# Decoder layer: a window's attention output four slots later, and the first norm's epsilon and negated mean on GpSimd

## The diff under test

Slots of the windows 0 to 3: the output product goes from 18, 30, 42, 54 to 22, 34, 46, 58, the residual from 20, 32, 44, 56 to 23, 35, 47, 59. On TensorE the output stands before the scores of its slot, and `add_state` moves from the front of its slot to the end. On VectorE `row_max` goes ahead of `residual1`. Every gather is now in the slot behind its transpose. The addition of epsilon and the negation of the mean leave VectorE: GpSimd adds epsilon in an operation of its own and negates in the product that it made before. Mean and variance lie in two places, used by turns.

```diff
 def out_slot(w):
-    return window_slot(w) + 4
+    return window_slot(w) + 8
 def residual_slot(w):
-    return window_slot(w) + 6
+    return window_slot(w) + 9
 def gather_slot(n):
-    at = EC * (n + 1)
-    return at + (2 if at in [residual_slot(w) for w in range(TT)] else 1)
+    return EC * (n + 1) + 1
...
-        mv1 = sb("mv1", [P, 2])
+        mv1 = sb("mv1", [P, 2, 2])
-        neg_mean1 = sb("neg_mean1", [P, 1])
...
             def root1(w):
-                pool.wait_ge(ln1_step, 4 * w + 4)
+                pool.wait_ge(ln1_step, 2 * w + 2)
+                nc.gpsimd.tensor_scalar(ve1[:], mv1[:, w % 2, 1:2], LN_EPS, None, ALU.add).then_inc(rs1_done, 1)
+                if w:
+                    pool.wait_ge(x1_done, w)
+                pool.wait_ge(rs1_done, 2 * w + 1)
                 nc.gpsimd.tensor_tensor(rs1[:], ve1[:], neg_half[:, 0:1], ALU.pow).then_inc(rs1_done, 1)
-                pool.wait_ge(rs1_done, w + 1)
-                nc.gpsimd.tensor_tensor(nm1[:], neg_mean1[:], rs1[:], ALU.mult).then_inc(nm1_done, 1)
+                pool.wait_ge(rs1_done, 2 * w + 2)
+                nc.gpsimd.tensor_scalar(nm1[:], mv1[:, w % 2, 0:1], rs1[:], -1.0, ALU.mult, ALU.mult).then_inc(nm1_done, 1)
...
-                    if residual_slot(w) + 2 == s:
+                    if min(residual_slot(w) + 2, CHUNKS) == s:
                         root1(w)
...
                 nc.vector.bn_stats(st1[:], r1[:]).then_inc(ln1_step, 1)
-                dve.wait_ge(ln1_step, 4 * w + 1)
-                nc.vector.bn_aggr(mv1[:], st1[:]).then_inc(ln1_step, 1)
-                dve.wait_ge(ln1_step, 4 * w + 2)
-                if w:
-                    dve.wait_ge(nm1_done, w)
-                nc.vector.tensor_scalar(ve1[:], mv1[:, 1:2], LN_EPS, None, ALU.add).then_inc(ln1_step, 1)
-                if w:
-                    dve.wait_ge(x1_done, w)
-                nc.vector.tensor_scalar(neg_mean1[:], mv1[:, 0:1], -1.0, None, ALU.mult).then_inc(ln1_step, 1)
+                dve.wait_ge(ln1_step, 2 * w + 1)
+                if w >= 2:
+                    dve.wait_ge(nm1_done, w - 1)
+                nc.vector.bn_aggr(mv1[:, w % 2], st1[:]).then_inc(ln1_step, 1)
...
                 if EC <= s < CHUNKS:
                     scan(s)
+                for a in range(UNITS):
+                    if max_slot(a) == s:
+                        row_max(a)
                 for w in range(TT):
                     if residual_slot(w) == s:
                         residual1(w)
-                for a in range(UNITS):
-                    if max_slot(a) == s:
-                        row_max(a)
...
                 if n and at == 0:
                     state_T(n - 1)
-                if n and at == 2:
-                    add_state(n - 1)
+                for w in range(TT):
+                    if out_slot(w) == s:
+                        attention_out(w)
                 for a in range(UNITS):
                     if a % 2 == 0 and max(max_slot(a) - SCORES_AHEAD, 0) == s:
                         scores(a)
...
                     if window_slot(w) + 3 == s:
                         context_T(w)
-                    if out_slot(w) == s:
-                        attention_out(w)
+                if n and at == 2:
+                    add_state(n - 1)
```

## The program it belongs to

```python
x = layernorm(x + attention(x))              # windows of 128 rows, 16 heads of 16, width 256 inside
x = layernorm(x + state_space(ctx, z=x))     # conv, softplus step sizes, scan over 512 steps, 16 states; y * silu(z)
x = layernorm(x + ternary_ffn(x))            # quantised rows, sign(W), 2048 wide

# attention, per window of 128 rows
probs = softmax(q @ k.T / 4 + rel_bias)
out   = (probs @ v) @ Wd + bd                # then x = layernorm(x + out), eps 1e-5
# state space, per state n
state = state * exp(delta * A[n]) + delta * u * B[n];   y += state * C[n]
```

## Where the time went without the edit

| | us |
|---|---|
| median of 3 runs (211.57 to 230.09) | 211.91 |
| the profiled execution's own time | 211.52 |
| its span, slowest core | 209.4 |
| spans of all cores | 204.7 to 209.4 |
| PE busy | 188.3 (90%) |
| DVE busy | 158.2 (76%) |
| ACT busy | 131.5 (63%) |
| POOL busy | 99.5 (47%) |

### Its profile

One profiled execution on the slowest core, in us unless ns is written; L12 is line 12 of the kernel. 1 busy time (PEld: TensorE's weight loads), 2 busy tenths in 40 slices (PEclk: granted clock), 3 DMA queues, 4 the chain that ended last, 5 costly groups with the idle time before them and its releaser, 6 DMA issues.

```text
span 209.4 us, 3244 instructions; the slowest of 8 cores (204.7 to 209.4 us)
## 1 busy us (share of the span) xinstructions
PE 188.3 (90%) x1187; PEld 141.1 (67%) x1187; DVE 158.2 (76%) x222; ACT 131.5 (63%) x257; POOL 99.5 (47%) x70
## 2 busy tenths in 40 slices
PE   7699999899989998999899999998849998999970
PEld 7242443359789885888678885887439997767620
DVE  0079089497899886997969986999996984784654
ACT  2054694468798968499838977498559911843300
POOL 1013000008989986689577986599982020000001
PEclk9889975999999999999999999999985999999997
DMA  5997049970101111622510711529705000000002
GB/s 154 241 329 286 10 69 319 366 300 2 64 26 40 63 66 40 223 47 71 211 64 5 258 69 46 220 25 311 327 3 200 0 3 0 0 2 0 3 0 100
DMA packets 6017, 23.89 MB, mean 114 GB/s; under 512 B 833, under 2 KB 1233, under 8 KB 4210
## 3 DMA queue, kind: packets, MB, share of 16 engines
q1 hardware_dynamic: 5538, 22.51, 32.2%
q10 hardware_dynamic: 464, 1.18, 2.1%
HBM read 23.12 MB, written 0.57 MB: 113 GB/s over the span
## 4 chain that ended last, share of the span: by engine, by line
PE 70%; DVE 12%; ACT 8%; issue 5%; DMA 3%; POOL 1%; POOLq 0%; ACTq 0%; DVEq 0%
PE bank L1140 8%; PE bank L1114 7%; DVE h L707 6%; PE bank L1126 6%; ACT probs L511 6%; PE bank L936 5%; PE bank L1078 5%; PE bank L932 4%; PE bank L1063 4%; PE bank L1011 4%; PE bank L1034 3%; DMA ctx_delta<-inT_dram 3%; PE bank L1135 3%; PE bank L1007 3%; PE bank L1020 3%
## 5 line engine op out<-in xcount | busy, mean ns | idle before, releaser
L375 POOL TENSOR_TENSOR b_x<-u,bc_row 128x1024 f32<-128x1024 f32 x30 | 71.4, 2395 | 30.4 <-DVE u L685 30.4
L707 DVE TENSOR_TENSOR_SCAN h<-bank,b_x 128x512 f32<-128x512 f32 x64 | 74.6, 1204 | 4.0 <-ACT bank L503 3.8
L503 ACT ACTIVATE bank<-ctx_delta,a_neg 128x512 f32<-128x512 f32 x64 | 43.4, 696 | 19.4 <-DVE h L707 19.1
L1140 PE MATMUL bank<-ones 128*128 128x128 f32 x214 | 31.7, 295 | 4.5 <-DVE acc L718 2.5
L1140 PEld LDWEIGHTS bank<-ones 128*128 128x128 f32 x214 | 28.2, 206 | 6.1 <-DVE acc L718 2.9
L399 POOL TENSOR_TENSOR h<-h,bc_row 128x512 f32<-128x512 f32 x16 | 20.3, 1270 | 16.5 <-DVE h L707 16.5
L511 ACT ACTIVATE probs<-bank,neg_max 128x128 f32<-128x128 f32 x64 | 18.2, 370 | 2.8 <-DVE neg_max L724 2.8
L1135 PE MATMUL bank<-ones,zeros 128*128 128x128 f32 x120 | 19.5, 281 | 0.0
L1135 PEld LDWEIGHTS bank<-ones,zeros 128*128 128x128 f32 x120 | 16.3, 191 | 3.8 <-issue 3.8
L1078 PE MATMUL bank<-ident,h 128*128 128x128 f32 x128 | 18.6, 290 | 0.2 <-POOL h L399 0.2
L394 POOL TENSOR_TENSOR rs<-ve,neg_half 128x1 f32<-128x1 f32 x2 | 1.3, 672 | 33.7 <-DVE ve L868 33.7
(11 more groups left out here) (129 smaller groups left out, 297.4 us busy)
## 6 DMA issues: line engine op xcount, KB each, us to landing
w_raw<-w_dram SPq DMA_DIRECT2D x6, 1024.0 KB, 8.2
bc_row<-bc_scratch SPq DMA_DIRECT2D x16, 320.0 KB, 4.7
d_a<-w_dram SPq DMA_DIRECT2D x4, 1024.0 KB, 11.2
xT_k<-xT_dram SPq DMA_DIRECT2D x1, 1024.0 KB, 12.6
x<-x_dram SPq DMA_DIRECT2D x1, 1024.0 KB, 15.5
xT_k<-w_dram SPq DMA_DIRECT2D x1, 1024.0 KB, 10.1
ctx_delta<-w_dram SPq DMA_DIRECT2D x1, 1024.0 KB, 4.6
wqkv<-wqkv_dram SPq DMA_DIRECT2D x1, 768.0 KB, 13.8
```

The costliest lines, as they stand in the source:

```text
L375: nc.gpsimd.tensor_tensor(b_x[:, n % 2, halves(i)], u[:, halves(i)], b_row[:, n % BROWS].unsqueeze(1).to_broadcast([P, EH, S]), ALU.mult)\
L503: nc.scalar.activation(bank_da[k % DA_BANKS][:], delta[:, c], ACT.Exp, scale=a_neg[:, c, n:n + 1])\
L707: nc.vector.tensor_tensor_scan(h[:, n % 2, c], bank_da[k % DA_BANKS][:], b_x[:, n % 2, c], 0.0, ALU.mult, ALU.add)\
L1140: mm(to[:, 0:P], ones[:], ones[:], start=True, stop=True)
```

## Expected

TensorE, nearest to full in the ring with VectorE and ScalarE, was taken as the bound, VectorE behind the last window. 211.9 - 3.0 + 1.1 = 210.0, less 0.2 for small operations: 209.8 us, range 206.8 to 212.6.

## Measured

Run time went up by 12.5%.

| | before | changed |
|---|---|---|
| median, us | 211.91 | 239.76 |
| runs, lowest to highest | 211.57 to 230.09 | 237.77 to 242.12 |
| ratio, 95% interval | | 1.1255 (1.1139 to 1.1372) |
| span of the profiled execution's slowest core | 209.4 | 235.7 |
| its own time | 211.52 | 237.77 |

A forecast was written before the change was run, and what follows sets the result against it.

The forecast's parts named there:

- The state products also move behind the scores and fill the wait of the other half.: On TensorE in the attention windows: state products (0.99 us) go behind the scores, into the other half's wait; no separate gain.
- At most the wait of 4.5 us comes back; I count two thirds: TensorE's wait for the exponentials over three windows (70 us): at most 4.5 us regained, 3.0 us counted.
- The wait grows by about 1.1 us: Behind the last window: the residual's 0.41 us wait for the output product grows by about 1.1 us, unhidden.
- The 3.71 us from which the forecast counted: Behind the last window, before the change: time from output start to residual start, 0.41 us of it waiting.
- Two tiny operations fewer on VectorE, 0.2 us: VectorE loses two tiny operations a window; 0.2 us taken off the forecast total.
- The rival named in the prediction: Gather, output, residual, next state transpose over one bank: 1.2 us more at each of four windows, 216.7 us; over 2% slower: 0.05.

## Afterwards

### Why the prediction was wrong

It forecast 209.8 us and gave 5% to a loss of over 2%; measured were 239.76 us, 12.6% more than before.

**The step that failed: "The state products also move behind the scores and fill the wait of the other half."** It looked at what the products would fill on TensorE, and not at who waits for them to end. The scan's result has two places in turn, and the scan of every fourth slot may start only when TensorE has read the state of two before. In the old order nobody ever waited for these products. Behind scores and values they start about 3 us later (the scores at 95.08 us, the products at 98.25), the scan stands, and behind it in VectorE's queue stands the row maximum of scores long done, behind that the exponentials, behind those TensorE's transposes: a wait put into the very ring of engines, TensorE to VectorE to ScalarE and back, that bounds the kernel. The new wait of the scan was 11.8 us in the changed kernel's least slowed core. There a window took 26.1 us where its output product ran at the higher clock and 27.8 at the lower, in place of 23.4. This is the main cause, and it is shown both ways: with the products alone moved and nothing else, the kernel took 241.96 us; with all of the change but this one move, 217.29; with the move kept and a third place for the scan's result, 219.38 at best (ratio 1.034). The Trainium skill, "Perfetto Trace Analysis", Optimization Strategy, says that a gap repeating through a stretch can mean too few buffers; the third place's effect agrees.

**Not priced at all: the clock.** The forecast took TensorE at full speed. Idle times of 1.5 to 1.9 us at the transposes recur in the windows, and over 60 to 160 us the granted clock was 0.81 to 0.95 on the eight cores, before 0.95 to 1.00, that is, TensorE went between 1.2 and 2.4 GHz. Spending part of these idle times on products of zeros raised it to 0.90 to 0.98 and won 7.5 us. With the state products alone moved, one core kept a mean clock of 0.96 and took 222.8 us, the others at 0.89 to 0.94 up to 236.9: some 15 us of the loss are waits, and the rest goes with the clock. The Trainium skill, "TensorE: Matmul & The Clock Gate", HAM oscillation, describes such a fall of the clock between bursts of matmuls, there with waits for a DMA; here the bursts wait for the exponentials, with the clock as above.

**"At most the wait of 4.5 us comes back; I count two thirds": nothing came back.** With the output in its new place and the state products in the old one, a window took 23.42 us, before 23.43. The output does fill TensorE's wait in front of the transposes, but it also holds up the transposes of a pair's first unit. ScalarE's copy of them stands ahead of the second unit's exponentials, so ScalarE waits 3.2 us there, 10.0 us for transposes in all, before 0.8, and TensorE still waits 4.1 us for exponentials, before 5.0. The filler was put on the path that it was to relieve.

**"The wait grows by about 1.1 us" behind the last window: right in kind, four times too small.** It grew from 0.41 to 4.95 us with the state products in their old place. Two scans instead of three stand between, as forecast, but the output product itself took 3.78 us instead of 1.98, and the bias product ahead of it 2.07 instead of 1.12, since the granted clock there was 0.58 and before 1.00. Just ahead of it, with no attention work left, TensorE had idled several times by 0.4 to 1.5 us. In the kernel before the clock fell there as well (0.69 over 151 to 162 us), but its output was already made. This is most of the 2.3% that is left when the state products are put back; VectorE was late by about 1 us before that, over the last attention units. The 3.71 us from which the forecast counted start with four products that only keep TensorE busy; the output began 0.6 us behind them, and the sum does not hang on it.

**Two tiny operations fewer on VectorE, 0.2 us: not contradicted.** Alone, GpSimd's part gave a ratio of 0.998 (0.9957 to 1.0003), 0.4 us less. Its interval just reaches 1.

**The rival named in the prediction** was that bank turns in consecutive slots make the engines wait on each other, to 216.7 us. VectorE's waits for the output did grow, from 5.9 to 14.4 us, but with the state products in front they were still 13.7 us and the windows kept their pace: they lie off the path, except behind the last window. The time of that kernel, 217.29 us, is near the rival's, by another way than it gave.

### What to carry to other kernels

Before an instruction is moved later in an engine's order, look up every wait on its semaphore, those for a free buffer above all: "nobody waits for it" in the trace holds only for the old place. A filler belongs in a gap only if what stands behind the gap is not itself awaited by the one who ends it. And where TensorE is kept at its clock by being busy, a new wait can cost twice, as itself and as slower matmuls after it.

### What the runs showed of the hardware

On core 1 of the changed kernel TensorE's waits for the exponentials between 60 and 160 us lasted 1.9 us at most and were ten in number, and the granted clock of this stage was 0.85. Core 6 of the same execution, with the same program, had 1.00 from 128 to 157 us and 0.88 from 70 to 99 us. The cores of one execution differ by 12 us in span (223.9 at a mean clock of 0.944, 235.7 at 0.888), where in the kernel before they differed by 4.7. A mean clock close to that of before is thus the sign by which to choose the core on which waits are compared. Even there each wait has to be read with the clock of its own stretch: the same output product took 3.40 us in one window of core 6 and 1.98 in the next, and the wait behind it 3.81 and 1.80.
